# The last two waits of a cross attention, filled with two products of the layer that follows

## The edit

In turn `n == N` part 0 now stands ahead of the five transposes that are left of the last pair, part 1 between them and the values product, and part 2 behind the values product; part 3 follows the transposes of the last output. Before, parts 0, 1 and 2 stood behind the values, behind the transposes of the output and behind the last head's values product. The wait for the last values product moves from TensorE's parts to VectorE's first two takes of their results; TensorE waits for the exponentials that read the banks instead.

```diff
@@ xattn, pe @@
             if turns(n) is not None:
                 turn_tile(*turns(n))
+            if n == N:
+                then.pe(e, w, 0)
             if 1 <= n <= N:
                 for t in range(8, KT):
                     turn_p(n - 1, t)
+            if n == N:
+                then.pe(e, w, 1)
             if n < N:
                 scores(n, 2)
                 scores(n, 3)
             if n > N:
                 for half in range(2):
                     turn(n - 2, half)
-                then.pe(e, w, 2)
+                then.pe(e, w, 3)
             if 1 <= n <= N:
                 values(n - 1, 0)
...
             if 1 <= n <= N:
                 values(n - 1, 2)
-            if n >= N:
-                then.pe(e, w, 2 * (n - N) + 1)
+            if n == N:
+                then.pe(e, w, 2)
         project(NT - 1)
@@ memory @@
     def pe_ahead(e, w, i):
-        summed_up(w)
-        part(e, w, i - 1)
+        w.wait_ge(*(c.exp_b if i == 3 else c.exp_a)(("x1", 4 * NB - 1)))
+        part(e, w, i)
 
     def pe(e, w):
-        for n in range(3, 8):
+        for n in range(4, 8):
             part(e, w, n)
...
     def dve_last(e, w):
+        summed_up(w)
         for n in (0, 2):
             take(e, w, n)
```

## What the kernel has to compute

```python
def _L1_xattn_ref(x, context, Wq, Wk, Wv, Wo, bo):      # context: 16 x 1601 x 192, 8 heads of 64
    q, k, v = (heads of) x @ Wq, context @ Wk, context @ Wv
    attn = softmax(einsum('bhid,bhjd->bhij', q, k) * d ** -0.5)
    return einsum('bhij,bhjd->bhid', attn, v).reshape(B, Sq, h * d) @ Wo + bo

def _L1_attn_ref(in_seq, t_k, t_v, t_q, W1, b1, W2, b2):
    def step(params, x):                                 # scanned over the 16 batches
        z, y = x @ t_k.T, x @ t_v.T
        grads = grad(loss_fn)(params, z, y)
        new_params = params - LR * grads
        return new_params, _recon(new_params, x @ t_q.T)
...
x = x + _L1_xattn_ref(_layernorm(x), ctx_768, ...)
x = x + _L1_attn_ref(_layernorm(x), ...)
```

## The kernel as it stood

| | before |
|---|---|
| median of three runs | 1829.05 us |
| the three runs | 1829.04, 1835.1, 1829.05 us |
| profiled execution, its own time | 1831.19 us |
| span of the profiled execution | 1829.3 us |
| granted TensorE clock, mean | 0.997 |
| TensorE busy with matmuls | 1768.9 us (97% of the span) |
| VectorE busy | 1347.6 us (74%) |
| ScalarE busy | 1018.4 us (56%) |
| GpSimd busy | 938.8 us (51%) |
| chain that ended last, share of TensorE | 77% |

### One profiled run, no edit

How to read it: one execution, slowest core, us unless ns; L and a number is a source line. 1 busy time by engine, 2 the same in 40 slices (tenths; PEclk the granted TensorE clock), 3 DMA queues, 4 the chain that set the end, 5 groups by cost and what they waited for, 6 DMA issues and landing times.

```text
span 1829.3 us, 44764 instructions
## 1 busy us (share of the span) xinstructions
PE 1768.9 (97%) x17870; PEld 1542.8 (84%) x17870; DVE 1347.6 (74%) x2790; ACT 1018.4 (56%) x2138; POOL 938.8 (51%) x1178
## 2 busy tenths in 40 slices
PE   7999999999999999999999999999999999999998
PEld 5888888888888778899999999999999986668887
DVE  6888888888888877667766767676777655767775
ACT  5677676767677745455444445444445434536664
POOL 3787877777777517445433334333433303524553
PEclk9999999999999999999999999999999999999999
DMA  6121111121110110044222222222223007051111
GB/s 166 38 74 39 38 39 38 53 59 38 38 38 3 60 51 1 26 120 117 64 64 64 64 64 64 64 64 64 77 76 87 15 1 304 1 187 32 33 32 16
DMA packets 50750, 113.11 MB, mean 62 GB/s; under 512 B 4928, under 2 KB 37264, under 8 KB 49008
## 3 DMA queue, kind: packets, MB, share of 16 engines
q1 hardware_dynamic: 46128, 105.13, 19.4%
q0 software_dynamic: 4416, 5.12, 1.6%
HBM read 105.78 MB, written 5.37 MB: 61 GB/s over the span
## 4 chain that ended last, share of the span: by engine, by line
PE 77%; DVE 13%; ACT 4%; issue 3%; DMA 2%; POOL 1%; SPq 0%; DVEq 0%; POOLq 0%; ACTq 0%
PE ps L104 8%; PE ps L166 7%; PE ps L1782 5%; PE ps L514 5%; PE ps L495 5%; PE ps L472 4%; DVE arenaR L1899 3%; PE ps L2769 3%; DVE arena L1905 3%; PE ps L1783 3%; PE ps L489 3%; PE ps L424 2%; PE ps L1706 2%; PE ps L2743 2%; PE ps L2744 2%
## 5 line engine op out<-in xcount | busy, mean ns | idle before, releaser
L617 DVE TENSOR_REDUCE arena<-ps 128x1 f32<-128x400 f32 (+1 forms) x512 | 257.7, 565 | 84.8 <-PE ps L472 84.4
L777 ACT ACTIVATE arena<-ps 128x384 f32<-128x384 f32 (+1 forms) x512 | 223.3, 524 | 95.0 <-PE ps L495 93.8
L1782 PE MATMUL ps<-arenaR 128*128 128x386 f32 x768 | 266.3, 392 | 1.4 <-DVE arenaR L1899 1.4
L878 POOL TENSOR_TENSOR arena<-arena 128x512 f32<-128x512 f32 (+1 forms) x152 | 197.2, 1298 | 77.6 <-ACT arena L777 69.3
L2009 ACT CAST arenaR<-ps 128x512 fp32r<-128x512 f32 (+1 forms) x256 | 123.0, 507 | 184.0 <-PE ps L166 175.0
L1783 PE MATMUL ps<-arenaR 128*128 128x194 f32 x768 | 194.8, 254 | 0.0
L166 PE MATMUL ps<-ident,wsb 128*128 128x128 f32 (+1 forms) x832 | 160.0, 273 | 5.0 <-DVE arenaR L1899 3.0
L2034 ACT ACTIVATE wsb<-ps,arena 128x1200 f32<-128x1200 f32 x64 | 80.9, 1264 | 132.0 <-DVE arena L1958 132.0
L1782 PEld LDWEIGHTS ps<-arenaR 128*128 128x128 f32 x768 | 145.5, 189 | 1.7 <-DVE arenaR L1899 1.6
L1783 PEld LDWEIGHTS ps<-arenaR 128*128 128x128 f32 x768 | 146.8, 191 | 0.0
L1899 DVE TENSOR_TENSOR arenaR<-ps,arenaR 128x512 fp32r<-128x512 f32 (+1 forms) x256 | 138.2, 581 | 4.0 <-ACT arenaR L2009 3.7
(11 more groups left out here) (387 smaller groups left out, 5098.2 us busy)
## 6 DMA issues: line engine op xcount, KB each, us to landing
wsb<-in_ctx SPq DMA_DIRECT2D x16, 1152.0 KB
wsb<-in_ctxT SPq DMA_DIRECT2D x16, 800.5 KB, 5.1
wsb<-in_ctxT SPq DMA_DIRECT2D x32, 400.2 KB, 7.6
gu<-in_m_gu SPq DMA_DIRECT2D x8, 1536.0 KB, 19.5
arena<-in_ctxT SPq DMA_DIRECT2D x15, 800.5 KB, 5.0
arena<-in_ctxT SPq DMA_DIRECT2D x30, 400.2 KB, 7.3
dn<-in_m_dn SPq DMA_DIRECT2D x8, 768.0 KB, 11.3
wsb<-in_f_w SPq DMA_DIRECT2D x2, 1024.0 KB, 5.8
```

Source lines behind the costliest of these rows:

```text
L617: e.tensor_reduce(mx4[n % 2][:, u, i:i + 1], ps[:, at("look", n, i, u), 0:400 + (i == 3)], AX.X, ALU.max).then_inc(c.maxed.at((n, i, u)), 1)
L777: e.activation(v[:, u, 0:128 * GN[s]], ps[:, at("st", n, s, u), 0:128 * GN[s]], ACT.Exp).then_inc(c.exp_a.at((x0, n, s, u)), 1)
L878: e.tensor_tensor(sums_p[0:k], sums_p[0:k], v[0:k, :, 128 * t:128 * t + 128], ALU.add).then_inc(added_p.at((n, s)), 1)
L1782: e.matmul(o, PTh[:, t, :], v[:, t, 0:386], start=(t == 0), stop=False)
```

## Measured

About level: a run takes 0.17% less time than it did.

| | before | after |
|---|---|---|
| median | 1833.16 us (22 runs, 1829.04 to 1841.71) | 1830.54 us (22 runs, 1826.89 to 1834.71) |
| ratio after to before | | 0.9983, 95% interval 0.9975 to 0.9991 |
| span of the profiled execution | 1829.3 us | 1829.8 us |
| mean granted clock of that execution | 0.997 | 0.993 |

A forecast was written before the change was run, and what follows sets the result against it. TensorE was taken to set the pace; the last tile's turn, held by the chain behind the projection, would come 1.27 us earlier and everything behind it shift whole: 1829.05 - 1.3 = 1827.75, predicted 1827.7 us, between 1826.0 and 1829.8.

The forecast's parts named there:

- The delay of the last values product: At TensorE's two waits: products of 1.72 us exceed them by 0.20 and 0.33 us, so the last values begin about 0.5 us later.
- The cap behind the projection: At the last tile's turn: TensorE waits about 1.1 us for addition, moments, root and normalisation; the turn gains 1.27 us.
- saving of its own: TensorE up to the last tile's turn: about 2.3 us saved, reaching it at 1511.8, but not kept whole.
- The base: Kernel time before the change, from which the forecast subtracted its gain: 1829.05 us.
- The strongest counter-case: Products in the waits delay the last pair by over 1.3 us, the projection comes later, ending at about 1830 us.

## Looking back

### Why the prediction was wrong in size

The main cause of the measured gain is what was forecast: two products of 1.72 us now run while TensorE would stand idle, and part of that is lost again to a chain behind the last projection. The stretch from just ahead of the two waits (VectorE's reciprocal of the last pair but one, the zero point of the times below) to the memory layer's first gram product fell from 36.72 to 34.78 us, by 1.94 us; a second profile of the kernel before gave 36.72 again. But 1.3 us were forecast, 3.1 us measured (interval 1.6 to 4.6), and the 1827.7 us forecast lies below the measured 1830.54. Three steps failed: the delay that the two products cause was put too high, the moved wait was put at nothing, and the sum started from too low a base.

**The delay of the last values product was mis-sized: 0.5 us forecast, 0.05 us measured.** The forecast set a product's 1.72 us against idle times of 1.52 and 1.39 us, and put the excess on the path. But an idle time in the timeline runs from the modelled end of a matmul to the next start, and matmuls overlap: in the kernel after, the product ahead of the last five transposes starts at 1490.30 and is printed with 1.88 us, to 1492.18, but the transposes start at 1492.01. From start to start there was more room. Before, the transposes on either side of the first wait started at 1490.73 and 1492.75, 2.02 us apart; after, with a product of 1.71 us between them, at 1489.97 and 1492.01, 2.04 us apart. From the five transposes to the values product it was 2.22 us before, with the second wait, and 2.20 us after, with the second product. The values product began 4.04 us behind the zero point in both kernels, and the reciprocal that follows its end came at 9.45 instead of 9.40. With two unused products put into the waits, and the useful ones left at their old places, that reciprocal came only 0.07 us later.

**A small gain was put at nothing: the moved wait.** Before, TensorE stood behind its own last values product until that was signalled, before it could start the next part. With the products at their old places and only that wait moved to VectorE, the way from the last pair's reciprocal to the projection was 5.84 instead of 6.16 us. The projection came 1.47 us earlier, not 0.75 as forecast: 0.45 us of the difference are the smaller delay, and about 0.3 us this wait.

**The cap behind the projection was read rightly, but its size came out right partly by luck, and its cause was not asked for.** The forecast let the last tile's turn wait about 1.1 us for the chain of addition, moments, root and normalisation, and let that chain keep its length; the wait is printed as 1.13 us. From the projection's start to the normalisation's end the chain took 7.18 us before and 7.29 us after, but only because two changes nearly cancel. The normalisation began 0.65 us sooner behind the projection, as VectorE no longer copied another product right ahead of it, and it took 1.97 instead of 1.21 us, beside GpSimd's memsets: it ended at 1511.55, the memsets at 1511.58 (before: 1513.67 and 1513.71). The Trainium skill, "SBUF — State Buffer", section "Who interferes with whom", says that VectorE in its two-port modes and GpSimd hold a port pair exclusively and that the second to issue is blocked until the first is done; the ends 0.03 and 0.04 us apart agree with that. Which of the two issued first after the change cannot be told from starts of 1509.58 and 1509.60; before, the memsets did (1511.72 against 1512.46).

With the memsets held until the normalisation was done, the latter took 0.41 us, the wait was gone and a further 1.14 us were gained. TensorE then came to the turn 3.07 us earlier than before the change; the forecast put this saving of its own at about 2.3 us, where its own times (1514.24 against 1511.77) give 2.47. The same hold in the kernel before left the way from the last pair's reciprocal to the gram product at 27.32 us, since TensorE came to that turn (1514.24) after the normalisation's end (1513.67).

What a filled wait is worth depends on this chain: with only the first wait filled and the wait moved, the projection came just as early as with both filled and the gain was 1.41 us; the second product added 0.53.

**The clock was left out.** In two of four profiles with both waits empty the granted clock fell behind them to 1.2 of 2.4 GHz, before rising again some 3 us later, and the last values product took 1.1 to 1.2 us more; in the other two, both of the unedited kernel before, it stayed up. In none of the four profiles with a wait filled did it fall there. The Trainium skill, "TensorE: Matmul & The Clock Gate", section "What's actually happening", says that "the default state is throttled, and activity releases the throttle"; that the clock fell right behind a stretch in which TensorE was busy for 1.17 of 4 us agrees. But over the same 4 us from the zero point TensorE was busy for 1.17 or 1.18 us in all four of these profiles, and in two the clock stayed up. The two in which it fell come from one chip, and the second profile of the unedited kernel from another. On the chip on which it fell, two profiles with a wait filled kept it up. So why it falls here in some executions and not in others is open, and that a filled wait keeps it up is suggested, not shown.

The executions as a whole point towards the clock too: a line fitted to 77 of them (five kernels, each with its own offset, and one slope) gives 1.5 us for 0.001 of mean clock. At equal clock the kernel after is 1.7 us below the kernel before (0.9 to 2.6, by resampling the executions), close to the trace's 1.94. Its mean clock was higher, 0.9959 in 22 executions against 0.9942 in 25 of before, which may have run on another chip; on the chip of those 25, the two kernels with one or both waits filled had 0.9953 and 0.9958, and the kernel with both waits empty and the wait moved 0.9939. So of the measured 3.1 us about 1.9 are shown as the worth of the change in this stretch, and the remainder fits a clock that is higher on average. That the clock makes it up, and how much of it arises at these two waits, is not shown; the interval of the measurement also contains 1.9 us alone.

**The base was low.** The forecast started from three runs with a median of 1829.05 us; 22 runs of the kernel before have a median of 1833.16, 4.11 us more. Two of those three are among the three fastest of the 22. The 1.3 us forecast, taken off 1833.16, would have given 1831.9, above the measured 1830.54 and not below it.

The strongest counter-case (the products delay the last pair by over 1.3 us) did not occur: 0.05 us.

### What to carry to other kernels

Size what fits into a wait of TensorE by the distance of the starts around it, less what the work between them takes, and not by the idle time that the timeline prints, which begins at a modelled end. What is moved ahead exposes the next chain: find the last link there and see what else runs beside it, since a memset that was free before can end the wait afterwards. Where executions spread by several us and the change moves two, compare the stretch in the traces from a common zero point, and the times at equal granted clock.

### What the runs showed of the hardware

The spread from execution to execution follows the granted clock. In the eight profiles the way from the first gram product to the end of the span took between 299.9 and 304.9 us, in the order of the clock granted from 1600 to 1650 us, the stretch from the memory layer's end into the experts' routing: 0.97 with 299.9, 0.93 with 301.7, 0.90 with 303.2 to 303.4, 0.86 with 304.9. Here before, and then after:

```profile
1600.00:1650.00 50.00, 45.56 (x210) 29.98 (x210) 33.14 (x107) 16.08 (x37) 11.33 (x29) 0.93 0.48 179
```

```profile
1600.00:1650.00 50.00, 46.20 (x193) 30.26 (x192) 30.77 (x96) 14.23 (x32) 9.46 (x23) 0.86 0.48 179
```

That is where the profiled execution after lost its lead. It was 2.70 us ahead at the first gram product, and from there to the first products of `cs` and `hT` (1609.16 before, 1606.46 after) both kernels took 81.51 us; from those to the first product of `ring` and `xr` (1650.97 and 1651.40) it was 41.81 us before and 44.94 us after, so that its span became 0.5 us longer. The four profiles with a wait filled had the lower clock there (0.86 to 0.90, against 0.90 to 0.97); in the executions as a whole their clock was the higher one, so no effect of the change on that stage is claimed.
